# Softmax exponentials as the stationary operand of the value product, sequence 1's LayerNorm moved into sequence 0's attention, and prologues worked in chunks

### Which function is being tuned?

```python
def attn(x, Wq, Wqr, Wkr, Wkvd, Wku, Wvu, Wo, lobo_log):   # T=2048, E=1024, H=16, DH=64, DR=32
    q = concat([heads(x @ Wq), rope(heads(x @ Wqr))])      # 96 per head
    latent = x @ Wkvd                                      # 256
    k = concat([heads(latent @ Wku), rope(x @ Wkr)])       # the rotary part is shared by the heads
    v = heads(latent @ Wvu)
    scores = where(causal, q @ k.T / sqrt(96), -inf)
    e = exp(scores - max(scores))
    a = e / (sum(e) + exp(lobo_log))
    return (a @ v) @ Wo
x = x + attn(layernorm(x))
x = x + bitlinear(silu(bitlinear(h, w_gate)) * bitlinear(h, w_up), w_down)   # h = layernorm(x), INNER=4096
```

### Which lines change?

- `PT` tiles become the weights and V, with a column of ones appended to each head (66 columns kept, 65 streamed), is streamed: the product comes out by query rows with its denominator in column 64. `sums` goes away. The product runs 5 steps behind the scores by keys, and 12 `PT` buffers stand where there were 44. VectorE divides each block out of PSUM and stores it as bf16 rows to `a_scr`; the FFN reads it with a transposing DMA, and GpSimd's multiplication and the two trips of the denominators through DRAM go away. The copy of the transposed maxima goes from VectorE to ScalarE.
- Sequence 1's LayerNorm is made by VectorE in attention 0's steps; its rows go to `h_scr` and come back transposed into `hT` in the last pair's steps (the last pair has no projections). Prologue 1 has no LayerNorm left.
- Prologues project the first pair's queries and keys inside each chunk, V is evicted by halves in alternating banks; prologue 0 loads weights when they are needed, its constants in `KT` are set by GpSimd, and `wo` goes through attention 0.

```diff
-    V = sb("V", [128, NST * E], BF16, att)
+    V = sb("V", [128, NST * H * VW], BF16, att)
...
-                    if i == 4:
-                        sync.wait_ge(wq_bf, P0 + 1)
-                        load_wq(sync, P0 + 1)
-                    if s == 0 and 6 <= i < 14:
-                        k = i - 6
-                        if k == 0:
-                            sync.wait_ge(a_w, 4)
-                        need(sync, a_wo, k - 1)
-                        sync.dma_start(
-                            out=wo32[k % 2][:],
-                            in_=d["wo"][128 * k:128 * k + 128, :]).then_inc(
-                                a_wo_in[k % 2], 16)
-                    if s == 0 and 8 <= i:
-                        k = i - 8
-                        sync.wait_ge(a_wo, k + 1)
-                        sync.dma_start(out=wo_scr[:, E * k:E * (k + 1)],
-                                       in_=wob[k % 2][:]).then_inc(
-                                           a_wo_out[k % 2], 16)
-                if s == 0:
-                    for b in range(2):
-                        sync.wait_ge(a_wo_out[b], 16 * 4)
-                else:
-                    sums_store(sync, 0, dn)
+                    if i + 4 < NST:
+                        load_x(i + 4)
+                    if i == 0:
+                        load_w(1, "wkr2", wr32)
+                        load_w(2, "wvu", w32[1])
+                    if i == 1:
+                        load_wq(sync, 0)
+                        load_tabk()
+                    if i == 2:
+                        sync.wait_ge(a_w, 1)
+                        load_w(3, "wku", w32[0])
+                    if i == 3:
+                        sync.dma_start(out=tabq[:],
+                                       in_=d["c_tabq"]).then_inc(a_tab, 16)
+                    if i == 8:
+                        sync.wait_ge(wq_bf, 1)
...
+                def projected_q(c):
+                    if s == 0 and c == 0:
+                        vector.wait_ge(a_tab, 16)
+                    for m in (2 * c, 2 * c + 1):
+                        q_times_table(
+                            vector,
+                            S[:, 3072 + 512 * (m % 2):3584 + 512 * (m % 2)],
+                            8 * P0 + m, c)
...
+                    vown.count(vector.memset(V3[:, :, DH:DH + 1], 1.0))
+                    stats(0)
+                    for i in range(1, NST):
+                        stats(i)
+                        hidden(i - 1)
+                        if i in (10, 14):
+                            rope((i - 10) // 4)
+                            projected_q((i - 10) // 4)
+                    hidden(NST - 1)
+                for c in range(2 if s == 0 else 0, 4):
                     rope(c)
-                if s == 0:
-                    vector.wait_ge(a_tab, 16)
-                for m in range(8):
-                    c, hd = divmod(m, 2)
-                    q_times_table(vector, S[:, 3584:4096], 8 * P0 + m, c)
+                    projected_q(c)
...
+                    def query(m, k0):
+                        if k0 == 0:
+                            tensor.wait_ge(wq_bf, P0 + 1)
+                            need(tensor, q_tm, 8 * P0 + m - 1)
+                        for k in range(k0, k0 + 4):
+                            mm = q_matmul(
+                                tensor, S[:, 3072 + 512 * (m % 2):
+                                          3584 + 512 * (m % 2)],
+                                P0, m % 2, c, k)
+                        if k0 == 4:
+                            mm.then_inc(q_ps, 1)
+
+                    def key(m):
+                        hd = m % 2
+                        if s == 0 and m == 0:
+                            tensor.wait_ge(a_w, 4)
+                        need(tensor, k_ev, 8 * P0 + m - 1)
+                        for k in range(2):
+                            mm = k_matmul(
+                                tensor,
+                                S[0:64, 1024 + 512 * hd:1536 + 512 * hd],
+                                0, hd, c, k)
+                        mm.then_inc(k_ps, 1)
+
                     tensor.wait_ge(a_lat, g + 1)
-                    for i in range(4 * c, 4 * c + 4):
-                        need(tensor, a_v, NST * s + i)
-                        for k in range(2):
-                            for n in range(2):
+                    for n in range(4):
+                        i = 4 * c + n
+                        if s == 0 and i == 0:
+                            tensor.wait_ge(a_w, 3)
+                        for f in range(2):
+                            need(tensor, a_v, 2 * (NST * s + i) + f - 1)
+                            for k in range(2):
                                 mm = tensor.matmul(
-                                    out=S[:, 2048 + 512 * n:
-                                          2048 + 512 * (n + 1)],
+                                    out=S[:, 2048 + 512 * f:2560 + 512 * f],
                                     lhsT=latT[:, T * k + 128 * i:
                                               T * k + 128 * i + 128],
-                                    rhs=wvu[:, E * k + 512 * n:
-                                            E * k + 512 * (n + 1)],
+                                    rhs=wvu[:, E * k + 512 * f:
+                                            E * k + 512 * (f + 1)],
                                     start=(k == 0), stop=(k == 1))
-                        mm.then_inc(a_v_ps, 1)
-                tensor.wait_ge(wq_bf, P0 + 1)
-                for m in range(8):
-                    c, hd = divmod(m, 2)
-                    need(tensor, k_ev, 8 * P0 + m)
-                    for k in range(2):
-                        mm = k_matmul(tensor, S[0:64, 3072:3584], 0, hd, c, k)
-                    mm.then_inc(k_ps, 1)
-                    need(tensor, q_tm, 8 * P0 + m)
-                    for k in range(8):
-                        mm = q_matmul(tensor, S[:, 3584:4096], P0, hd, c, k)
-                    mm.then_inc(q_ps, 1)
+                            mm.then_inc(a_v_ps, 1)
+                        if n == 2:
+                            key(2 * c)
+                        query(2 * c + n // 2, 4 * (n % 2))
+                    key(2 * c + 1)
...
+    NSTEP = NMAIN + LP + 3
     m_items = [(Q, hd, t, c) for Q in range(4) for hd in range(2)
...
+                  for i in range(NST) for f in range(3)}
+    next_root = {122 + 120 * b: b for b in range(4)}
+    next_half = {128 + 120 * (i // 4) + 8 * (i % 4) + 4 * f: (i, f)
+                 for i in range(NST) for f in range(2)}
+    next_store = {138 + 120 * (i // 4) + 8 * (i % 4): i for i in range(NST)}
+    next_transpose = {584 + 4 * i: i for i in range(NST)}
 
...
+                    if s == 0 and x in next_load:
+                        i = next_load[x]
+                        need(sync, n_h, i - 3)
+                        sync.dma_start(
+                            out=xb[i % 4][:],
+                            in_=d["x"][1, 128 * i:128 * i + 128, :]).then_inc(
+                                n_x_in[i % 4], 16)
+                    if s == 0 and x in next_store:
+                        i = next_store[x]
+                        sync.wait_ge(n_h, i + 1)
+                        sync.dma_start(out=h_scr[128 * i:128 * i + 128, :],
+                                       in_=hb[i % 2][:]).then_inc(
+                                           n_out[i % 2], 16)
+                    if s == 0 and x in next_transpose:
+                        i = next_transpose[x]
+                        if i == 0:
+
+                            sync.wait_ge(q_ps, 8 * NPAIR)
+                            for b in range(2):
+                                sync.wait_ge(n_out[b], 16 * 8)
+                        sync.dma_start_transpose(
+                            out=hT3[:, :, 128 * i:128 * i + 128],
+                            in_=h_scr[128 * i:128 * i + 128, :]).then_inc(
+                                n_hT[i // 4], 16)
                     at = stream(x, LP + 2)
...
+                    if at and at[1] in e_end:
+                        P = NPAIR * s + at[0]
+                        Q, hd = e_end[at[1]]
+                        U = 8 * P + 2 * Q + hd
+                        a = 64 * (2 * at[0] + hd)
+                        sync.wait_ge(o_sb, U + 1)
...
+                            out=a_scr[s, 4 * Q:4 * Q + 4, :,
+                                      a:a + 64].rearrange("i q e -> q i e"),
+                            in_=oS[U % 2][:].rearrange(
+                                "q (i e) -> q i e", i=4)).then_inc(
+                                    o_out[U % 2], 16)
...
-                def product(p, Q, j):
-                    B = 4 * (NPAIR * s + p) + Q
-                    off = max(0, 128 * (j - 4 * Q))
-                    tensor.wait_ge(
-                        e_exp, NMAIN * s + 80 * p + e_pos[(Q, 1, j)] + 1)
+
+
```

(139 more changed lines are left out.)

437 lines of the change are left out of this document (161 added, 276 removed).

### What does the profiler show before the change?

One profiled execution on the slowest core, in us unless ns is written; L12 is line 12 of the kernel. 1 busy time (PEld: TensorE's weight loads), 2 busy tenths in 40 slices (PEclk: granted clock), 3 DMA queues, 4 the chain that ended last, 5 costly groups with the idle time before them and its releaser, 6 DMA issues. The chain is left out here.

```text
span 3157.0 us, 52373 instructions; the slowest of 8 cores (3147.6 to 3157.0 us)
## 1 busy us (share of the span) xinstructions
PE 2864.3 (91%) x15010; PEld 1181.8 (37%) x15010; DVE 1939.8 (61%) x3111; ACT 1223.7 (39%) x2062; POOL 650.8 (21%) x1060
## 2 busy tenths in 40 slices
PE   2789999999478999999938999999999999999997
PEld 0233333333123333333313444444444444444443
DVE  5377777777337777777715556556555655655552
ACT  1257777777225777777722111111111111111110
POOL 1333333331024555554300000000000000000000
PEclk9889999999788999999969999999999999999998
DMA  8443333323624444443562233233323323332321
GB/s 228 126 121 108 108 105 99 105 92 95 164 60 128 127 128 123 126 125 115 155 202 63 62 85 78 58 87 76 78 64 84 77 59 86 77 76 65 84 57 47
DMA packets 335312, 315.76 MB, mean 100 GB/s; under 512 B 213056, under 2 KB 286400, under 8 KB 334016
## 3 DMA queue, kind: packets, MB, share of 16 engines
q1 hardware_dynamic: 335040, 312.41, 36.8%
HBM read 212.99 MB, written 49.02 MB: 83 GB/s over the span
## 5 line engine op out<-in xcount | busy, mean ns | idle before, releaser
L903 DVE TENSOR_REDUCE nmx<-S 128x1 f32<-128x512 f32 (+3 forms) x1280 | 766.0, 609 | 276.1 <-PE S L770 156.7
L954 ACT ACTIVATE PT<-S 128x512 bf16<-128x512 f32 (+3 forms) x1280 | 665.5, 531 | 329.3 <-PE S L786 156.3
L1244 ACT ACTIVATE gates<-psG,fg 128x1024 f32<-128x1024 f32 x128 | 142.6, 1114 | 928.4 <-PE psG L1193 928.0
L770 PE MATMUL S<-KT,QT 96*128 96x512 bf16 (+3 forms) x1280 | 460.0, 360 | 35.8 <-DVE nmx L903 27.1
L1193 PE MATMUL psG<-w8g,xqT 128*128 128x512 fp8e4 x2048 | 464.3, 380 | 25.1 <-DMA xqT<-xq 13.4
L786 PE MATMUL S<-QT,KT 128*128 128x512 bf16 (+3 forms) x1280 | 445.3, 348 | 39.6 <-ACT PT L954 37.7
L1193 PE MATMUL psU<-w8u,xqT 128*128 128x512 fp8e4 x2048 | 464.5, 380 | 15.4 <-DVE gup L1304 15.4
L1211 PE MATMUL psD<-w8d,gqT 128*128 128x512 fp8e4 x2048 | 449.6, 380 | 13.0 <-DMA gqT<-gupq 13.0
L1304 DVE TENSOR_TENSOR gup<-psU,gates 128x1024 f32<-128x1024 f32 x128 | 156.5, 1223 | 405.1 <-PE psU L1193 405.1
L243 PE MATMUL S<-w8g,w8u 128*128 128x512 bf16 x1024 | 370.4, 380 | 6.4 <-DVE qtmp L258 6.4
L1225 POOL TENSOR_TENSOR aT<-uT,rT 128x1024 bf16<-128x1024 f32 x32 | 78.9, 2465 | 1343.1 <-DMA rT<-r_scr 1343.1
(11 more groups left out here) (103 smaller groups left out, 2812.8 us busy)
## 6 DMA issues: line engine op xcount, KB each, us to landing
wr<-wgT SPq DMA_DIRECT2D x64, 512.0 KB, 4.4
wr<-wuT SPq DMA_DIRECT2D x64, 512.0 KB, 4.2
wr<-wdT SPq DMA_DIRECT2D x64, 512.0 KB, 3.9
xb<-x SPq DMA_DIRECT2D x32, 512.0 KB, 5.4
w8u<-wqp SPq DMA_DIRECT2D x16, 1024.0 KB, 8.3
u_scr<-uS SPq DMA_DIRECT2D x64, 256.0 KB, 2.5
uT<-u_scr SPq DMA_DIRECT2D x32, 512.0 KB, 4.4
rT<-r_scr SPq DMA_DIRECT2D x64, 256.0 KB, 6.0
```

The costliest lines, as they stand in the source:

```text
L770: mm = tensor.matmul(out=bank(n % 2, w), lhsT=QT[P % 2][hd][0:96, 128 * i:128 * i + 128], rhs=KT[P % 2][hd][0:96, 512 * c:512 * c + w], st ...
L903: vector.tensor_reduce(out=nmx[U % 2][:, a:a + 1], in_=bank(n % 2, w), axis=AX.X, op=ALU.max, negate=True).then_inc(m_max, 1)
L954: scalar.activation(out=pt(p, Q, hd, j, off), in_=bank(2 + n % 2, 512, off), func=AF.Exp).then_inc(e_exp, 1)
L1244: scalar.activation(out=gates[u % 2][:], in_=psG[:], func=AF.Silu, scale=fg[:, t:t + 1]).then_inc(f_gate, 1)
```

### How fast was the old version?

| | |
|---|---|
| median of 3 runs | 3158.66 us (3157.17 to 3178.49) |
| profiled execution, its own time | 3158.57 us |
| span of its slowest core (range of 8) | 3157.0 us (3147.6 to 3157.0) |
| busy, share of span: TensorE / VectorE / ScalarE / GpSimd | 91% / 61% / 39% / 21% |

### What was expected?

The prediction took TensorE to bound attention but not the prologues. Savings of 80 us (attention), 65 (prologue 1), 40 (prologue 0) and 5 (drains, hand-over) make 190 off 3158.66: 2970 us, range 2900 to 3050.

### What happened to the run time?

The kernel now needs 5.4% less time.

The kernel takes 2990.91 us in place of 3157.91 us beside it (medians of four executions each). One of the four of the changed kernel took 3127.46 us, with half of the chip at a lower clock; without it their median is 2989.59 us, and the ratio of the mean times to those of before is 0.9455 (95% interval 0.9406 to 0.9505). The forecast was 2970 us, with a range of 2900 to 3050.

A forecast was written before the change was run, and what follows sets the result against it.

The forecast's parts named there:

- The nearest rows ... start 0.06 us apart; at that pace 16 us: Attention: a pair's 272 new product matmuls, priced like matmuls with 128 streamed columns and new weights, take 16 us.
- So 8 us are saved in a pair ... 80 us: Attention: products and sums fall from about 24 to 16 us a pair; 5 to 6 us counted over 15 pairs, 80 us.
- VectorE ... comes close to the new bound there: Attention 0: VectorE gains division and LayerNorm and nears the bound, so 5 to 6 us a pair count, not 8.
- 65 us saved: Prologue 1: rows ready and projections inside the chunks; 272 matmuls take 80 us in place of 146.
- 40 us: Prologue 0: LayerNorm starts earlier, fewer bytes compete and the tail after the last chunk goes, saving 40 us.
- 5 us: Drains and hand-over: 5 us saved.
- the FFN, which was to stay: FFN stage: its time was forecast to stay unchanged.
- The way to the other side: Attention: unhidden weight loads add 8 us a pair, VectorE stalls attention 0; about 3190 us; slower by over 1%: 0.03.

### Why was the prediction right, and where its terms were not?

**The main cause.** The kernel became faster mostly because its two prologues were rearranged, and for the rest because attention's products cost TensorE less; moving sequence 1's LayerNorm brought nothing. Of the prologues' 93 us, 32 come back when the projections stand behind the chunks again (3023.07 us). For attention's part no run puts the old products back; it is read from the stage times. With that LayerNorm put back into prologue 1 the kernel took 2989.59 us against 2990.91. Taking that run as the middle, the 166.3 us between the two profiled spans divide like this (the parts add up to 166.5, since that run's prologue 0 is 0.2 us shorter; attention 1 is taken from the changed kernel, in that run it took 652.3 us):

| part | from to, us | difference |
|---|---|---|
| prologues rearranged, LayerNorm left in prologue 1 | 160.7 to 114.0 and 142.2 to 95.9 | -93.0 |
| products with the exponentials as weights | attention 648.1 to 609.9 and 677.9 to 650.5 | -65.6 |
| LayerNorm of sequence 1 moved | prologue 1 95.9 to 72.5, attention 0 609.9 to 634.8 | +1.5 |
| hand-over and FFN | 14.3 to 8.4 and 1513.8 to 1510.3 | -9.4 |

**Direction, time and range were right.** Faster was forecast at 2970 us, 190 us off, within 2900 to 3050; it came to 2990.91. The terms were not all right, and part of the closeness is luck: of the 190 us, attention was put 39 us too high (80 forecast, 41 measured), while the prologues, the hand-over and the FFN together were 16 us too low.

**"The nearest rows ... start 0.06 us apart; at that pace 16 us": too dear by half.** The prediction priced the 272 new product matmuls of a pair of heads by matmuls with 128 streamed columns. Matmuls with fresh 128x128 weights and 65 streamed columns start 0.03 us apart, four in 0.12 us. The products of a pair of heads cost 8.2 us and not 16, so TensorE's need in a pair fell by 16 us, from its 80 to about 64.

**"So 8 us are saved in a pair ... 80 us": the step that failed.** It forecast 80 us less for the two attention stages: TensorE's saving priced as time, as if TensorE stayed the bound. Attention fell by 41 us in all (13.3 and 27.4). After the change TensorE needs about 64 us of a pair of 77 and mostly waits for the rest. Work was added and taken away to show it. With every product issued twice, 131 us more for TensorE, the kernel grew by only 57 us. With the maxima over half of the columns, 14 us less for VectorE in a pair, a pair of attention 1 went from 77.0 to 75.2 us; with the exponentials over half, 11 us less for ScalarE, to 74.8; with both, to 72.5. So neither engine alone sets the pace, and their mean load doesn't either. Long single instructions do a good part: with ScalarE's absolute sums of FFN weights, 1.05 us each, cut to 64 of 1024 columns, only 8 us of its time, a pair of attention 0 without the LayerNorm went from 75.5 to 72.6 us and TensorE's waiting for ScalarE in 300 us from 17.3 to 4.3. Each score stream has two banks of PSUM. While ScalarE spends 1.15 us on a sum and its read-out, both banks fill and TensorE stops. VectorE's division (0.22, 0.18 and 0.42 us, 1.10 us with the waits between them) should do the same; no run shortened it, and none gave a stream a third bank. TensorE's waits of both kinds were 2.0 us in 300 before and 28.5 after; that its longer steps had hidden the long instructions is the likely reading, not a tested one. Of the 8 us between 72.5 and 64 some 6 are still waits for the two engines, by an estimate from the distances between TensorE's starts; the same long instructions were still in that kernel.

**"VectorE ... comes close to the new bound there": undersized, and VectorE is the smaller part.** The prediction took 2 to 3 us off each pair for VectorE's division and LayerNorm together. The LayerNorm alone costs attention 0 24.9 us, 3.1 a pair (609.9 without it, 634.8 with it): pairs go from 75.5 us to between 76.8 and 81.9. VectorE gets 5.1 us more to do in a pair, but the LayerNorm's square roots, four in the stage, run on ScalarE. Each stands between two loads of ScalarE's function table, and TensorE waits 2.6 to 3.1 us for the exponentials behind them. From the timeline of the changed kernel:

```profile
227.81 1.28 ACT L1017 ACT_TABLE_LOAD   x1
229.11 0.30 ACT L1017 ACTIVATE nsd<-nmv,epsc 128x4 f32<-128x4 f32 x1
229.43 1.28 ACT L991 ACT_TABLE_LOAD   x1
...
231.46 0.38 PE L810 MATMUL S<-QT,KT 128*128 128x512 bf16 x1 [3.13 <-ACT PT L991]
```

As each of these four waits ends, TensorE's granted clock is down to 0.50 of full speed, its lower level of 1.2 GHz, for 3.4 to 6.8 us, 20.5 us in all. With the LayerNorm back in prologue 1 attention 0 has neither these loads nor these four stretches. Counted from start to start of TensorE's matmuls, about 5 of the 24.9 us are waits for VectorE, 7 are waits for ScalarE, and 12 are matmuls that follow each other more slowly without a wait, 8 to 9 of them at the lower clock. This division is an estimate from the two traces; no run takes the square roots alone off ScalarE.

**"65 us saved" in prologue 1: the size was right, the reason mostly not.** It fell by 69.7 us. The prediction put the 37.50 us wait for the first transposed rows first. With the LayerNorm left in prologue 1 that wait is still 27.6 us, yet the prologue takes 95.9 us against 142.2 before: 46 us came without the move. 12 us of prologue 1 are the projections inside the chunks (84.4 us with them put last, 72.5 as changed). TensorE's waits and busy time in that stage, before and with the LayerNorm left there, divide the 46 us another way: 10 are the shorter wait for the first rows, 15 are waits for the evictions of V, which are gone, 12 are TensorE's busy time for the same matmuls (76.2 to 64.6 us), and the rest are smaller waits. The waits for V before, alike in both prologues (total us, times, longest):

```profile
PE S L562 <- ACT V L508: 15.0, 12, 1.2
```

With the projections put last 4.3 us of them are left in prologue 1 and 7.2 in prologue 0, so V's halves in alternating banks hide one part and the projections between them the other. What shortened the wait for the first rows (four buffers of x instead of three, loads in another order) and what share of the busy time is the granted clock (0.77 of full speed in prologue 1 before, 0.83 with the LayerNorm left there, 0.95 as changed) was not separated.

**"40 us" in prologue 0 and "5 us" for drains and hand-over: near.** They measured 46.5 and 5.9, with 3.5 us more in the FFN, which was to stay. 19.4 us of prologue 0 are the order of the projections: with them put after all chunks it took 133.6 us and not 114.2. The LayerNorm does start earlier: the first matmul comes at 46.0 us in place of 56.6.

**The way to the other side** (loads of 128x128 weights not hidden, so 8 us more in each pair and 3190 us) didn't come about: 0.03 us apart is half of the price of the nearest rows, not double.

### What carries over to other kernels?

When a change takes work off the engine that bounds a stage, price the stage at what the other engines and their buffers allow next, not at the work removed: here 16 us off TensorE's 80 gave 3 us of a pair. With two buffers between engines look at the longest single instruction of the engine that empties them, not only at its busy share: ScalarE was busy for 238 of 300 us and still made TensorE wait. And moving work from a stage that waits into one that is full is no gain in itself; measure both stages, and look at every engine that the moved work touches: here, by estimate, four short visits to ScalarE cost TensorE more than VectorE's larger share of the work did.

### What did the runs show of the hardware?

Fresh weights cost far less than expected where all tiles have the full shape. Four pairs of weight load and matmul with 65 columns start 0.03 us apart, although each load is recorded with 98 ns; doubled, 4352 more of them (272 in each of 16 pairs) added only 57 us to the whole kernel. The Trainium skill, TensorE: Matmul & The Clock Gate, section "Back-to-back issue gap", gives about 81 ns for a sustained pair of load and matmul at 128 columns; the trace shows 0.06 us at 128 columns and 0.03 us at 65, and the measurement decides. The same page, "Weight-path perf modes — Fast Weight Load (FWL) and DoubleRow", says that full 128-column weights that are not fp32 are loaded in a faster way by themselves; the trace does not separate this. A key matmul with 64 columns of weights among full ones holds TensorE for 0.34 us where a full one of the same 512 columns takes 0.22, but in the prologues sixteen matmuls in a row with 32 columns of weights, each with its own load, start 0.22 us apart as well; as far as these rows show, what costs is the change of shape.

A square root between exponentials cost ScalarE far more than itself in the changed kernel's attention 0: 0.30 us of work stands between two table loads of 1.28 us.

A prologue that keeps TensorE fed also keeps its clock. In prologue 1 the granted share of the full clock was 0.76 when 37.50 us of waiting came first, and 0.95 when the first matmul came 4.24 us after attention's work; 274 matmuls took 75.92 us of busy time in the one and 64.17 us in the other.
